# Expert stage: router logits with the router matrix as weights and the tokens moving, turned back by five small products

### What does this kernel compute?

```python
def _layernorm(x, axis=-1, eps=1e-05): ...

def _L0_ffn_ref(hidden_states, sim_matrix, gates, q_proj, k_proj, v_proj, o_proj):
    B, T, C, H, E, MIN_E = (4, 512, 256, 128, 16, 2)
    ...
    xn = x / jnp.maximum(jnp.linalg.norm(x, axis=-1, keepdims=True), 1e-12)
    sn = sim_matrix / jnp.maximum(jnp.linalg.norm(sim_matrix, axis=0, keepdims=True), 1e-12)
    logits = xn @ sn - jax.nn.sigmoid(gates)
    gated = jax.nn.relu(logits)
    ...
    w = jax.nn.softmax(masked, axis=-1)          # masked: gated, with the two best experts where none is active

    def moe_proj(p):
        y = jnp.einsum('nc,ech->neh', x, p)
        return jnp.einsum('ne,neh->nh', w, y)
    q, k, v = (moe_proj(p).reshape(b, t, -1) for p in (q_proj, k_proj, v_proj))
    attn = softmax(q @ k.T / sqrt(h)); o = attn @ v
    z = jnp.einsum('ne,nh->enh', w, o)
    return jnp.einsum('enh,ehc->nc', z, o_proj)

h = tok(x, L0_tok_weight, L0_tok_weighted_sum)   # (16, 512, 256)
h = jnp.concatenate([h, txt], axis=1)            # (16, 640, 256)
h = h + attention(_layernorm(h))                 # 16 heads, causal
h = h + _L0_ffn_ref(_layernorm(h))               # 16 experts; the part that the change is in
```

### What was edited?

The router matrix becomes the weights: `sim_two` holds its high and low halves side by side (32 columns), and the transposed tokens move, 320 at a time. For each half of the tokens and each of the two channel chunks, one product of `sim_two` with the tokens' high half gives 32 rows (high*high in rows 0 to 15, low*high in rows 16 to 31), and one product of the high half of `sim_two` with the tokens' low half adds to rows 0 to 15. These 8 products are a new piece `("logits", 0)` at step 55. ScalarE copies the 32 x 640 result to SBUF (`logit_t`, plain f32). Piece `("route", 0)` moves to step 58 (and the other route pieces one step with it); there five plain f32 products, with 128 columns of `logit_t` as weights and the 16 columns of `fold` moving, add the two halves and put the tokens back on the partitions. `fold` is two 16 x 16 identities, one under the other, made once.

```diff
--- before.py
+++ after.py
@@ -1099,8 +1099,9 @@
         sim_ss = sb("c_sim_ss", [P, E])
         sim_rn = sb("c_sim_rn", [P, E])
         sim_n = sb("c_sim_n", [P, NC, E])
-        sim_hi = sb("c_sim_hi", [P, NC, E], F32R)
-        sim_lo = sb("c_sim_lo", [P, NC, E], F32R)
+        sim_two = sb("c_sim_two", [P, NC, 2 * E], F32R)
+        fold = sb("c_fold", [2 * E, E])
+        logit_t = sb("c_logit_t", [2 * E, T])
         gates = sb("c_gates", [P, E])
         gate_e = sb("c_gate_e", [P, E])
         gate_1 = sb("c_gate_1", [P, E])
@@ -1209,6 +1210,8 @@
         xf_turned = sem("c_xf_turned")
         xf_high = sem("c_xf_high")
         xf_low = sem("c_xf_low")
+        logit_rows = sem("c_logit_rows")
+        logit_out = sem("c_logit_out")
         logit_done = sem("c_logit_done")
         route = sem("c_route")
         gexp_done = sem("c_gexp_done")
@@ -1260,8 +1263,9 @@
         for c in range(NC):
             PIECES[47 + 6 * c].append(("turn_xf", c))
         for n in range(ROUTE_PARTS):
-            PIECES[57 + 6 * n].append(("route", n))
-        NEXT = ("stats", "norm", "turn_xf", "route")
+            PIECES[58 + 6 * n].append(("route", n))
+        PIECES[55].append(("logits", 0))
+        NEXT = ("stats", "norm", "turn_xf", "logits", "route")
 
         def iterate(eng, expert, piece):
 
@@ -1444,6 +1448,9 @@
                 if kind == "turn_xf":
                     act.wait_ge(xf_turned, NC * b + n + 1)
                     nc.scalar.copy(xt_hi[:, s, n], x_flat[:, 0:T]).then_inc(xf_high, 1)
+                if kind == "logits":
+                    act.wait_ge(logit_rows, b + 1)
+                    nc.scalar.copy(logit_t[:].rearrange("e (a k) -> e a k", a=2), x_bank[0:2 * E, :, 0:HALF]).then_inc(logit_out, 1)
                 if kind == "route" and n == 0:
                     act.wait_ge(route, ROUTE * b + 3)
                     nc.scalar.activation(gexp[:], gated[:], ACT.Exp).then_inc(gexp_done, 1)
@@ -1468,9 +1475,11 @@
                     nc.vector.tensor_scalar(gate_1[:], gate_e[:], 1.0, None, ALU.add).then_inc(set_up, 1)
                     dve.wait_ge(set_up, 4)
                     nc.vector.reciprocal(gate_s[:], gate_1[:]).then_inc(set_up, 1)
-                    nc.vector.tensor_copy(sim_hi[:], sim_n[:]).then_inc(set_up, 1)
-                    dve.wait_ge(set_up, 6)
-                    nc.vector.tensor_tensor(sim_lo[:], sim_n[:], sim_hi[:].bitcast(F32), ALU.subtract).then_inc(set_up, 1)
+                    nc.vector.tensor_copy(sim_two[:, :, 0:E], sim_n[:]).then_inc(set_up, 1)
+                    nc.vector.tensor_tensor(fold[:], ident[0:2 * E, 0:E], ident[0:2 * E, E:2 * E], ALU.add).then_inc(set_up, 1)
+                    dve.wait_ge(set_up, 7)
+                    nc.vector.tensor_tensor(sim_two[:, :, E:2 * E], sim_n[:], sim_two[:, :, 0:E].bitcast(F32),
+                                            ALU.subtract).then_inc(set_up, 1)
 
             def low_halves(e):
 
@@ -1567,7 +1576,7 @@
                     if kind == "turn_xf" and n == 0:
                         router_weights(1)
                         low_halves(0)
-                    if kind == "route" and n == 0:
+                    if kind == "logits":
                         router_weights(2)
                 if kind == "stats" and n == NT - 1:
                     dve.wait_ge(stat_done, NT * (b + 1))
@@ -1745,16 +1754,23 @@
                     for t in range(NT):
                         last = nc.tensor.transpose(x_flat[:, t * P:(t + 1) * P], xf[:, t, n * P:(n + 1) * P], ident[:])
                     last.then_inc(xf_turned, 1)
+                if kind == "logits":
+                    if b == 0:
+                        pe.wait_ge(set_up, 8)
+                    pe.wait_ge(xf_low, NC * (b + 1))
+                    for half in range(2):
+                        cols = slice(half * HALF, (half + 1) * HALF)
+                        for c in range(NC):
+                            nc.tensor.matmul(x_bank[0:2 * E, half, 0:HALF], sim_two[:, c], xt_hi[:, s, c, cols],
+                                             start=(c == 0), stop=False)
+                            last = nc.tensor.matmul(x_bank[0:E, half, 0:HALF], sim_two[:, c, 0:E], xt_lo[:, s, c, cols],
+                                                    start=False, stop=(c == NC - 1))
+                    last.then_inc(logit_rows, 1)
                 if kind == "route" and n == 0:
-                    if isinstance(b, int) and b == 0:
-                        pe.wait_ge(set_up, 7)
-                    pe.wait_ge(xf_low, NC * (b + 1))
+                    pe.wait_ge(logit_out, b + 1)
                     for t in range(NT):
-                        rows, dst = slice(t * P, (t + 1) * P), x_flat[:, t * E:(t + 1) * E]
-                        for c in range(NC):
-                            nc.tensor.matmul(dst, xt_hi[:, s, c, rows], sim_hi[:, c], start=(c == 0), stop=False)
-                            nc.tensor.matmul(dst, xt_hi[:, s, c, rows], sim_lo[:, c], start=False, stop=False)
-                            last = nc.tensor.matmul(dst, xt_lo[:, s, c, rows], sim_hi[:, c], start=False, stop=(c == NC - 1))
+                        last = nc.tensor.matmul(x_flat[:, t * E:(t + 1) * E], logit_t[:, t * P:(t + 1) * P], fold[:],
+                                                start=True, stop=True)
                     last.then_inc(logit_done, 1)
 
             iterate(pe, expert, piece)
```

### Where does the old version spend its time?

How to read it: one execution, slowest core, us unless ns; L and a number is a source line. 1 busy time by engine, 2 the same in 40 slices (tenths; PEclk the granted TensorE clock), 3 DMA queues, 4 the chain that set the end, 5 groups by cost and what they waited for, 6 DMA issues and landing times.

```text
span 3606.2 us, 61945 instructions
## 1 busy us (share of the span) xinstructions
PE 3464.6 (96%) x24532; PEld 2910.1 (81%) x24532; DVE 2823.3 (78%) x6503; ACT 1030.9 (29%) x1606; POOL 536.8 (15%) x795
## 2 busy tenths in 40 slices
PE   7999989999999998699999999999999999999998
PEld 7888855555555555699999999999999999999996
DVE  6777788888888884577787788778778878878876
ACT  4555555555555565110110110110010011011012
POOL 0000022323232323100000000000000000000002
PEclk9999999999999999799999999999999999999999
DMA  6666454344444440200000000000000000000000
GB/s 216 220 206 224 163 145 97 92 111 93 110 94 103 97 106 24 99 33 8 23 15 10 21 16 23 8 15 23 8 16 23 8 15 23 8 23 16 14 2 23
DMA packets 99505, 231.96 MB, mean 64 GB/s; under 512 B 13392, under 2 KB 53968, under 8 KB 99216
## 3 DMA queue, kind: packets, MB, share of 16 engines
q1 hardware_dynamic: 99216, 228.00, 21.8%
HBM read 153.59 MB, written 74.38 MB: 63 GB/s over the span
## 4 chain that ended last, share of the span: by engine, by line
PE 55%; DVE 3%; issue 1%; ACT 0%; POOL 0%; DMA 0%; POOLq 0%; DVEq 0%
PE c_q_ps L1677 12%; PE c_q_ps L1679 12%; PE c_q_ps L1678 12%; PE c_y_ps L1735 4%; PE c_y_ps L1736 4%; PE c_y_ps L1737 4%; PE c_y_ps L1712 2%; PE c_y_ps L1707 1%; DVE c_h_res L1651 1%; PE c_x_ps L1697 1%; PE c_x_ps L1698 1%; PE c_x_ps L1699 1%; PE c_x_ps L1746 1%; PE c_x_ps L1757 1%; PE c_x_ps L1756 1%
## 5 line engine op out<-in xcount | busy, mean ns | idle before, releaser
L1677 PE MATMUL c_q_ps<-c_p_hi,c_xt_hi 128*128 128x384 f32 x2560 | 886.9, 346 | 9.7 <-DVE c_qkv L1495 4.9
L1679 PE MATMUL c_q_ps<-c_p_hi,c_xt_lo 128*128 128x384 f32 x2560 | 867.7, 339 | 0.0
L1678 PE MATMUL c_q_ps<-c_p_lo,c_xt_hi 128*128 128x384 f32 x2560 | 864.9, 338 | 0.0
L828 DVE TENSOR_REDUCE b_neg_max<-ab_ps 128x1 f32<-128x512 f32 (+3 forms) x1536 | 685.7, 483 | 107.7 <-PE ab_ps L951 80.4
L1677 PEld LDWEIGHTS c_q_ps<-c_p_hi,c_xt_hi 128*128 128x128 f32 x2560 | 484.0, 189 | 44.5 <-issue 10.6
L1678 PEld LDWEIGHTS c_q_ps<-c_p_lo,c_xt_hi 128*128 128x128 f32 x2560 | 484.5, 189 | 25.2
L1679 PEld LDWEIGHTS c_q_ps<-c_p_hi,c_xt_lo 128*128 128x128 f32 x2560 | 483.9, 189 | 0.0
L1498 DVE SCALAR_TENSOR_TENSOR c_qkv<-c_q_ps,c_w,c_qkv 128x384 f32<-128x384 f32 x600 | 368.6, 616 | 102.8 <-PE c_q_ps L1679 99.0
L1498 DVE SCALAR_TENSOR_TENSOR c_qkv_odd<-c_q_ps,c_w,c_qkv_odd 128x384 f32<-128x384 f32 x525 | 323.7, 616 | 91.2 <-PE c_q_ps L1679 77.2
L1651 DVE SCALAR_TENSOR_TENSOR c_h_res<-c_y_ps,c_wn,c_h_res 128x256 f32<-128x256 f32 x609 | 293.4, 482 | 42.1 <-PE c_y_ps L1737 8.5
L791 ACT ACTIVATE b_ex_odd<-ab_ps 128x1024 f32<-128x1024 f32 (+1 forms) x256 | 248.5, 971 | 173.0 <-PE ab_ps L971 168.5
(11 more groups left out here) (231 smaller groups left out, 6110.8 us busy)
## 6 DMA issues: line engine op xcount, KB each, us to landing
a_x_in<-x_t SPq DMA_DIRECT2D x16, 2048.0 KB, 9.5
s_pieces<-a_pieces SPq DMA_DIRECT2D x16, 1920.0 KB, 6.9
s_h<-a_h SPq DMA_DIRECT2D x16, 640.0 KB, 10.8
s_v<-a_v_out SPq DMA_DIRECT2D x16, 640.0 KB, 7.8
b_v_in<-s_v SPq DMA_DIRECT2D x16, 640.0 KB, 12.3
b_h<-s_h SPq DMA_DIRECT2D x16, 640.0 KB, 4.0
s_h<-b_h SPq DMA_DIRECT2D x16, 640.0 KB, 2.9
c_h_ln<-s_h SPq DMA_DIRECT2D x16, 640.0 KB, 3.9
```

The lines of the kernel that those rows point to most:

```text
L828: last = nc.vector.tensor_reduce(neg_max[:, g % 2, j, to:to + 1], mx_bank[:, unit % 2 if b else 0, col:col + k1 - k0], AX.X, ALU.max, nega ...
L1677: nc.tensor.matmul(dst, xt_hi[:, s, c, rows], p_hi[:, c, e], start=(c == 0), stop=False)
L1678: nc.tensor.matmul(dst, xt_hi[:, s, c, rows], p_lo[:, c, e], start=False, stop=False)
L1679: last = nc.tensor.matmul(dst, xt_lo[:, s, c, rows], p_hi[:, c, e], start=False, stop=(c == NC - 1))
```

### How fast was the old version?

| | before |
|---|---|
| time, median of 3 runs | 3610.34 us (3610.01 to 3613.64) |
| profiled execution: its time, its span | 3607.97 us, 3606.2 us |
| TensorE matmul (PE) busy | 3464.6 us, 96% |
| TensorE weight loads (PEld) busy | 2910.1 us, 81% |
| VectorE (DVE) busy | 2823.3 us, 78% |
| ScalarE (ACT) busy | 1030.9 us, 29% |
| GpSimd (POOL) busy | 536.8 us, 15% |
| chain of waits that ended last | PE 55%, DVE 3%, issue 1% |

### What was expected?

TensorE was taken to bound the expert stage. Per batch 3.36 us of old router work goes and 2.4 us is added, saving about 0.95 us in each of 16 batches, 15 us in all: 3595 us, range 3588 to 3604.

### What happened to the run time?

Change in run time: -0.21%.

In 15 runs beside each other the changed kernel took 3606.44 us (3601.6 to 3608.89), the kernel before 3611.61 us (3607.21 to 3622.05). The ratio is 0.9979, with a 95% interval of 0.9971 to 0.9987: faster, by 5.2 us. The profiled execution took 3606.51 us, its span is 3604.8 us against 3606.2 us, so this pair of profiles shows only 1.4 us of the gain; the profiled run of before (3607.97 us) is among the quickest of its kernel.

A forecast was written before the change was run, and what follows sets the result against it.

The forecast's parts named there:

- That TensorE bounds the stage: Expert stage: TensorE bounds the kernel, with matmuls under way for 119.73 of 120 us at full clock, VectorE at 95.58.
- That all TensorE time saved in a batch is saved from the end: Expert stage: whatever TensorE saves per batch comes off the end, about 0.95 us in each of 16 batches, 15 us.
- The prices of the new products: Router on TensorE: 8 F32R products about 1.2 us, ten folding instructions 1.1 us plus 0.1 us exit; 2.4 us together.
- The strongest way to a slower kernel: Fold on TensorE: 0.25 us per plain f32 pass, fold 2.5 us, piece 3.8, kernel near 3617; slower overall had chance 0.04.
- The copy of the logits on ScalarE hidden: ScalarE, expert stage: three projection steps before the copy is needed and ScalarE idle nine tenths, so it should stay hidden.
- the first batch little changed: First batch, where the stage starts up and nothing hides the copy: little expected either way; no size given.

### Why was the prediction wrong?

The forecast was 3595 us, 15 us below before, in a range of 3588 to 3604. The changed kernel took 3606.44 us against 3611.61 us, 5.2 us less, outside the range.

**The main cause.** Most of the forecast gain went to products that the change did not touch. The new tiles were allocated in the middle and moved the turned tokens, which are the weights of the projection products, by 2624 bytes, which is 20.5 times 128. The untouched projection products became slower, 21 of them taking 3.70 us instead of 3.64. It shows mostly in the first 40 of a batch's 80 steps, where a step of six such products alone takes 1.06 us instead of 1.04; in the last 40, with products of the output between them, a step takes about 1.75 us either way. That costs 0.92 to 0.96 us in a batch, more than the 0.79 us that the new router saves. The same 2624 bytes as an unused tile in the kernel before made that kernel take 3633.91 us instead of 3610.47, with no instruction touched; the changed kernel with its new tiles allocated last took 3588.62 us. With the tiles last and only the turned tokens moved by 64 bytes (the tiles behind them by 128) it took 3601.87 us.

**That TensorE bounds the stage: right.** Matmuls were under way for 119.73 of 120 us before and 119.31 after. This is also why so small a change of their pace shows in the time. The border between two batches is an exception: there TensorE waits for VectorE.

**That all TensorE time saved in a batch is saved from the end: this is the step that failed.** It took for granted that everything outside the piece keeps its pace. At full clock a batch, measured from the router's first VectorE instruction to that of the next batch, went from 130.30 us to 129.52 by the new router alone (new tiles last, route pieces at their old steps), rose by 0.92 us to 130.44 with the new places of the tiles, and by another 0.31 us to 130.75 with the new steps. Over the last 13 of the 15 distances between batches, which no start-up touches, that is -10.1 us, +12.0 us and +4.0 us.

**The steps of the route pieces: overlooked.** The four pieces of routing work moved one step nearer to the batch border, and the first projection of the next batch waited 0.69 us for VectorE instead of 0.27. With the pieces back at their old steps the wait was 0.25 us and the kernel took 3601.23 us. The reading is that the last piece, which holds VectorE for 1.7 us, puts it behind TensorE, and that VectorE catches up step by step, as it needs about 1.3 us a step against TensorE's 1.75; one step nearer to the border leaves one step less for that. The last piece was not moved alone.

**The prices of the new products: nearly right.** The eight products that make the logits were priced at 1.2 us and took 1.16. The five products that turn them back (the fold) were priced at 1.2 us and took 1.41: ten instructions as counted, but 0.12 us apart instead of 0.11, with 0.09 us of entry that the sum did not have. So the piece saves 0.79 us and not 0.95, in 16 batches 12.6 us instead of 15. The strongest way to a slower kernel, a fold at 0.25 us an instruction, did not come. The Trainium skill, page "TensorE: Matmul & The Clock Gate", section "LDWEIGHTS (loading the stationary operand)", says that a weight load goes by its columns and not by its rows. The trace agrees: loading 32 x 128 weights for the fold took 187 ns, loading 128 x 128 for the old router 192 ns.

**The copy of the logits on ScalarE hidden, the first batch little changed: right.** TensorE waited for the copy once, 0.8 us. In the first batch the router's logits reached VectorE about 1 us earlier.

**The clock: overlooked, and it helped.** In the profile of before the granted clock fell from 2.4 to 1.2 GHz six times in the steady part, each time within 1 us of the end of a router piece, in which TensorE had been running 30 products of 16 columns. A batch with a fall took 1.5 to 1.7 us longer; the five in the last 13 batch distances make 7.8 us. None of the profiles of the six kernels with the new router has a fall there, and the kernel before with only its tiles moved has 12, so it is the old router piece that goes with them. Why the clock falls behind some of these pieces and not behind others is open. Sum over the 13 distances: -10.1 + 12.0 + 4.0 - 7.8 = -1.9 us, where the two profiles differ by 2.0 us (1701.7 against 1699.7 us). Timed over 15 runs the gain is 5.2 us. The 15 timed runs of before spread wider than those of the changed kernel, 15 us against 7 us, and falls in varying number fit that: in eight more runs of the kernel before, the mean granted clock goes from 0.984 in the quickest (3608.22 us) to 0.980 in the slowest (3620.18 us). The profile with 12 falls instead of 6 has 0.981 instead of 0.984, so an estimate from these two is 0.0005 for a fall, and 0.004 is about eight falls, or 12 us at 1.5 us each. The profile of before, at 3607.97 us, would then be one with few falls, and the profiles would differ by less than the medians for that reason; no trace of a slower run shows it directly.

Without either side effect the kernel takes 3584.19 us against 3610.47 us beside it, 26 us less, where 15 were forecast. Between the two profiles lie 26.0 us. The last 13 batch distances make 18.0 of them, 10.1 by the shorter router and 7.8 by the falls of the clock, which the forecast did not have in its sum. Another 3.3 us lie in the first two distances, which hold the sixth fall, and 1.4 us behind the last. The remaining 3.3 us lie ahead of the first router result; 2.2 of them passed before the expert stage's first product and are no gain of this change.

### What carries over to other kernels?

A new buffer in the middle of an allocation can change the pace of instructions that read a later one: put new buffers last, or compare the pace of some instructions that were not touched before judging the change. Where a stage is full, a piece of work on the second engine must keep its distance from the next point at which the first engine waits for all of it. Pieces of many tiny products cost more than their own time if the granted clock falls behind them, so a trace should be looked through for falls next to them.

### What was not expected of the hardware?

- The pace of F32R products with 384 moving columns depends on where the tiles lie in SBUF, by the runs most of all on the place of the weights: 173 ns from start to start in the kernel before, 176 to 177 ns with the weights 20.5 times 128 bytes further on (21 products in 3.64 us against 3.70 and 3.71). Moving the weight tiles by 64 bytes, and those behind them by 128, made a batch of 129.79 us 0.91 us longer. A move of all later tiles by 21 times 128 bytes still cost 0.27 us a batch; what that depends on was not found.
- The Trainium skill, page "SBUF — State Buffer", section "Who interferes with whom", gives TensorE independent read ports for the moving operand and for weights, and says that only the port pair of VectorE and GpSimd causes contention. By that no other engine should slow the weight reads here. Yet the unused tile of 2624 bytes made a batch at full clock 0.93 us longer (131.23 us against 130.30) and the kernel 0.57% slower. Whether the slower pace comes from another engine's accesses, against that rule, or from the weight reads alone was not tried; where the rule and the measurement would differ, the measurement decides.
- The granted clock fell to half while matmuls were under way without a gap, behind some of the router pieces of 30 products of 16 columns at 0.11 us each: 6 times between 1520 and 3520 us in the kernel before, 12 times with its tiles moved by 2624 bytes, never with the new router.
